# The last 750 destinations of passes 4 to 7: dense units against gathered rows

**Profiler page.** One profiled execution on the slowest core, in us unless ns is written; L12 is line 12 of the kernel. 1 busy time (PEld: TensorE's weight loads), 2 busy tenths in 40 slices (PEclk: granted clock), 3 DMA queues, 4 the chain that ended last, 5 costly groups with the idle time before them and its releaser, 6 DMA issues.

```text
span 2546.2 us, 38385 instructions
## 1 busy us (share of the span) xinstructions
PE 2453.8 (96%) x15567; PEld 1443.8 (57%) x15567; DVE 1301.7 (51%) x3601; ACT 591.8 (23%) x704; POOL 163.6 (6%) x119
## 2 busy tenths in 40 slices
PE   2889999899999999999999999999999999999998
PEld 1778999755555555555555544455555455555555
DVE  7888888568777566676666233332122122212222
ACT  3779999640000111111111000000000000000000
POOL 4000000020000111111111000000000200000000
PEclk9999999999999999999999999999999999999999
DMA  6726222357776666666666565555544545555554
GB/s 179 91 95 85 100 100 103 152 147 241 234 233 214 177 185 195 179 183 190 188 183 177 151 194 150 150 144 139 141 135 137 137 139 136 138 141 151 150 154 111
DMA packets 295436, 396.27 MB, mean 156 GB/s; under 512 B 82392, under 2 KB 282836, under 8 KB 291796
## 3 DMA queue, kind: packets, MB, share of 16 engines
q1 hardware_dynamic: 244104, 326.15, 46.0%
q10 hardware_dynamic: 50348, 65.65, 8.0%
q0 software_dynamic: 800, 1.94, 0.2%
HBM read 343.49 MB, written 50.18 MB: 155 GB/s over the span
## 4 chain that ended last, share of the span: by engine, by line
PE 89%; DVE 3%; DMA 2%; issue 2%; SPq 1%; POOL 1%; DVEq 1%; ACT 1%; POOLq 0%; ACTq 0%
PE PS L1734 83%; PE PS L1925 1%; SPq L547 1%; PE PS L1932 1%; PE PS L1933 1%; DMA HR<-adjacency 1%; DVE TB L990 1%; POOL AT L695 0%; PE PS L1875 0%; PE PS L1930 0%; PE PS L1929 0%; PE PS L1903 0%; PE PS L1888 0%; PE PS L1947 0%; DMA cnt_vec<-CW 0%
## 5 line engine op out<-in xcount | busy, mean ns | idle before, releaser
L1734 PE MATMUL PS<-HR,HN 128*128 128x500 fp8e3 (+1 forms) x5096 | 1058.7, 365 | 0.8 <-DVE AT L1237 0.5
L1734 PE MATMUL PS<-HR,AGN 128*128 128x500 fp8e3 (+1 forms) x4606 | 911.7, 349 | 5.4 <-DMA HR<-adjacency 3.3
L1734 PEld LDWEIGHTS PS<-HR,HN 128*128 128x128 f16 x5096 | 489.1, 97 | 516.1 <-issue 2.9
L1734 PEld LDWEIGHTS PS<-HR,AGN 128*128 128x128 f16 x4606 | 445.0, 97 | 406.7 <-issue 4.3
L1734 PE MATMUL PS<-TB 128*128 128x245 f16 x1250 | 320.4, 275 | 25.9 <-DVE TB L990 16.9
L990 DVE TENSOR_TENSOR TB<-HN,HR 128x1240 f16<-128x1240 f16 x250 | 199.3, 797 | 0.0
L1234 DVE SCALAR_TENSOR_TENSOR AT<-PS,SC,TB 128x384 f32<-128x384 f32 (+24 forms) x50 | 21.6, 472 | 325.0 <-PE PS L1734 316.4
L1597 ACT ACTIVATE SD<-VE 128x4 f32<-128x4 f32 (+1 forms) x39 | 8.1, 207 | 695.7 <-DVE VE L1279 695.7
L1237 DVE TENSOR_SCALAR AT<-PS,SC 128x384 f32<-128x384 f32 (+24 forms) x50 | 21.6, 473 | 282.0 <-PE PS L1734 277.2
L990 DVE TENSOR_TENSOR TB<-iot,HN 128x640 f16<-128x640 f16 x250 | 121.8, 487 | 60.0 <-PE PS L1734 59.2
L1734 PEld LDWEIGHTS PS<-TB 128*128 128x128 f16 x1250 | 123.1, 99 | 49.9 <-DVE TB L990 12.7
(11 more groups left out here) (248 smaller groups left out, 1653.0 us busy)
## 6 DMA issues: line engine op xcount, KB each, us to landing
HR<-adjacency SPq DMA_DIRECT2D x588, 437.5 KB, 3.5
AT<-source_lanes ACTq DMA_DIRECT2D x49, 544.0 KB, 5.0
AT<-in_edge_attr_dram ACTq DMA_DIRECT2D x144, 128.0 KB, 3.2
adjacency<-HN SPq DMA_DIRECT2D x9, 1531.2 KB, 5.4
adjacency<-HR SPq DMA_DIRECT2D x8, 1531.2 KB, 5.7
adjacency<-TB SPq DMA_DIRECT2D x8, 1531.2 KB, 5.7
HR<-adjacency SPq DMA_DIRECT2D x49, 218.8 KB, 2.5
AT<-in_edge_attr_dram ACTq DMA_DIRECT2D x48, 160.0 KB, 4.3
```

What stands on the lines that cost most here:

```text
L1734: return t_.matmul(out_, w, m, start=start, stop=True, skip_group_check=True)
```

**Timings so far.**

- median of 3 runs: 2549.13 us (2548.49 to 2550.88)
- profiled execution: 2547.96 us
- its span: 2546.2 us
- TensorE busy: 2453.8 us (96%), 15567 matmuls
- VectorE busy: 1301.7 us (51%)
- ScalarE busy: 591.8 us (23%)
- GpSimd busy: 163.6 us (6%)
- adjacency slices loaded: 588 of 437.5 KB, 49 of 218.8 KB
- chain that ended last: TensorE 89% of the span, line 1734 alone 83%

**Task.**

```python
src = jnp.concatenate([_s, _d, _loop]); dst = jnp.concatenate([_d, _s, _loop])
_o = jnp.argsort(dst, stable=True)
src = src[_o]; dst = dst[_o]
...
x = _layernorm(x + _L0_gnn_ref(...)); x = _layernorm(x + _L1_gnn_ref(...))
x = _layernorm(x + _L2_gnn_ref(...)); x = _layernorm(x + _L3_gnn_ref(...))
# inside each: 
agg = jax.ops.segment_sum(h[src], dst, num_segments=6250)   # GCN adds a self-loop once more
```

**Patch.** Passes 1 to 3 stay dense. From pass 4 on only the first 11 units (destinations 0 to 5499) are dense. The last 750 destinations (5500 to 6249) are summed from tiles of 128 edges: SyncE stores each unit's split rows to DRAM (512 bytes a node, high and low half side by side), GpSimd fetches the source rows of a tile with one indirect DMA, and TensorE multiplies them with a one-hot of 118 columns that VectorE makes once, in pass 4, and that is kept. There are 111 tiles in 13 batches of 9; batch k stands after piece 14 + 19k/5 of the pass. Self-loops beyond those in the edge list come from 14 further matmuls with the identity. A pass becomes 77 pieces; the sums of the gathered destinations are taken up as two units after pieces 52 and 66.

```diff
-    ALL = PCS * LASTP
+    GPASS = 4
+    NUG = 11
+    PCG = NUG * PIECES
+    NODEG = SD_ * UNITS[NUG][0]
+    SPLITG = 45 * P
+    GTILES = [(g, j) for g in range(NG) for j in range(J)
+              if P * g - MARGIN + PARTS[PART[j]][2] + WIN - PARTS[-1][2] > NODEG]
+    TILESB = 9
+    BATCHES = [GTILES[k:k + TILESB] for k in range(0, len(GTILES), TILESB)]
+    NBT = len(BATCHES)
+    GRING = 4
+    BASE = [PCS * (p - 1) if p <= GPASS else PCS * (GPASS - 1) + PCG * (p - GPASS) for p in range(1, LASTP + 2)]
+    ALL = BASE[LASTP]
...
+    Rd = [nc.dram_tensor(f"split_rows_{k}", (NP, 2 * P), f16).ap() for k in range(2)]
...
+        GSEG = [(NODEG, SPLITG, PS[:, 3072:3584]), (SPLITG, N, PS[:, 3584:4096])]
...
-        SOON = {"turn": {5: 7, 6: 5}}
-
-
         PAIR = 2 * PIECES
 
+        ORDER = [("dense", d) for d in range(7)] + [("rows", 0), ("dense", 7), ("dense", 8), ("rows", 1), ("dense", 9), ("dense", 10)]
+        assert len(ORDER) == NU
+
+        ROWS_END = [52, 66]
+        NEEDB = [max(k for k, ts in enumerate(BATCHES) for g, j in ts
+                     if P * g - MARGIN + PARTS[PART[j]][2] < hi_) + 1 for _, hi_, _ in GSEG]
+
+        def kind(p, u):
+            return ORDER[u] if p >= GPASS else ("dense", u)
+
+        def place(n):
+
+            p = max(p for p in range(1, LASTP + 2) if BASE[p - 1] <= n)
+            return p, n - BASE[p - 1]
+
         def turn_of(n):
-            i = n % PCS
+            p, i = place(n)
             return (i % 2, i // 2) if n < PAIR else divmod(i, PIECES)
 
         def end_of(p, u):
-            return PAIR - 2 + u if p == 1 and u < 2 else PCS * (p - 1) + PIECES * u + PIECES - 1
+            how, d = kind(p, u)
+            if how == "rows":
+                return BASE[p - 1] + ROWS_END[d]
+            return PAIR - 2 + u if p == 1 and u < 2 else BASE[p - 1] + PIECES * d + PIECES - 1
 
         def due(step):
 
             at_ = {}
             for p, lag in LAG[step].items():
                 for u in range(NU):
-                    late = SOON.get(step, {}).get(p, lag) if u == NU - 2 else lag
-                    at_.setdefault(end_of(p, u) + late, []).append((p, u))
+                    at_.setdefault(end_of(p, u) + lag, []).append((p, u))
             return at_
 
         DUE = {step: due(step) for step in LAG}
         ENDS = {end_of(p, u): (p, u) for p in range(1, LASTP + 1) for u in range(NU)}
 
-        NEED = [next(k + 1 for k in range(NU) if BE[k] >= min(QB * (j + 1), NB)) for j in range(PIECES)]
+        GATHERED_AT = {BASE[p - 1] + 14 + 19 * k // 5: (p, k) for p in range(GPASS, LASTP + 1) for k in range(NBT)}
 
         EP = [PCS + 8 + g * (2 * PCS - 12) // (NG - 1) for g in range(NG)]
         LP = [PAIR + 1 + g * (PCS - PAIR - 6) // (NG - 1) for g in range(NG)]
+        HOTS_AT = {BASE[GPASS - 1] + 3 * k + 2: k for k in range(NBT)}
...
-        def blocks(u):
-            return (BE[u - 1] if u else 0), BE[u]
-
-        def slot_cols(u):
-            b0, b1 = blocks(u)
+        def blocks(p, u):
+            how, d = kind(p, u)
+            if how == "rows":
+                return (43, 45) if d == 0 else (45, NB)
+            return (BE[d - 1] if d else 0), 43 if p >= GPASS and d == NUG - 1 else BE[d]
+
+        assert P * 42 < NODEG <= P * 43 and SPLITG - NODEG <= 512 and BE[NUG - 1] == 42
+
+        def need(p, j):
+
+            return max(u for u in range(NU) if blocks(p, u)[0] < QB * (j + 1))
...
+                    for p_, u in DUE["low"].get(n - RING, ()):
+                        if GPASS <= p_ + 1 <= LASTP:
+                            k, (b0, b1) = (p_ + 1) % 2, blocks(p_, u)
+                            sp.wait_ge(s_split, splits(p_, u))
+                            for e, half in enumerate((HI[k], LO[k])):
+                                sp.dma_start(rows(Rd[k])[:, b0:b1, e * P:(e + 1) * P],
+                                             half[:, b0 * P:b1 * P].rearrange("p (b f) -> p b f", f=P)).then_inc(s_rst[k], 16)
+                    sp.wait_ge(s_af[m], n // RING + 1)
                     c_ = SD_ * QB
...
+                def gathered(p, k):
+
+                    q = NBT * (p - GPASS) + k
+                    if q >= GRING:
+                        pool.wait_ge(s_gs, q - GRING + 1)
+                    for e, (g, j) in enumerate(BATCHES[k]):
+                        t = g * J + j
+                        g_.indirect_dma_start(out=GROWS[q % GRING][:, e, :], out_offset=None, in_=Rd[p % 2][:, :],
+                                              in_offset=bass.IndirectOffsetOnAxis(ap=srcI[:, t:t + 1], axis=0)).then_inc(s_gt[q % GRING], 16)
...
-                bias_5()
+                pool.wait_ge(s_eam, NG + 1)
+                for p in range(GPASS, LASTP + 1):
+                    pool.wait_ge(s_rst[p % 2], 16 * 2 * NU * ((p - GPASS) // 2 + 1))
+                    for k in range(NBT):
+                        gathered(p, k)
+                    if p == 6:
+                        bias_5()
...
-                i = end_of(p, u) % PCS
-                dve.wait_ge(s_af[i % RING], slot_turns(i % RING) * (p - 1) + i // RING + 2)
+                n = end_of(p, u)
+                how, d = kind(p, u)
+                if how == "dense":
+                    dve.wait_ge(s_af[n % RING], n // RING + 2)
+                if p >= GPASS and how == "rows":
+                    dve.wait_ge(s_gs, batch_done(p, NEEDB[d] - 1))
...
+                    if p >= GPASS and d == NUG - 1:
+                        dve.wait_ge(s_gs, batch_done(p, NEEDB[0] - 1))
+                        cut = b1 * P
+                        parts.append((c1_, cut, to[:, c1_ - b0 * P:cut - b0 * P], GSEG[0][2][:, 0:cut - c1_], SCG[:, p:p + 1]))
...
+            def tile_hots(k):
+                t0, n, w = BATCHES[k][0][0] * J + BATCHES[k][0][1], len(BATCHES[k]), WIN - PARTS[-1][2]
+                v.tensor_tensor(hot_bytes(k), iot[:, 0:w].unsqueeze(1).to_broadcast([P, n, w]),
+                                dstF[:, t0:t0 + n].unsqueeze(2).to_broadcast([P, n, w]), ALU.is_equal, saturate=False).then_inc(s_gho, 1)
...
-                    p, i = n // PCS + 1, n % PCS
+                    p, i = place(n)
+                    if n == BASE[GPASS - 1]:
+                        v.tensor_scalar(SCG[:, :], SC[:, :, 1], UNIT, None, ALU.mult)
+                        dve.drain()
+                    if n in HOTS_AT:
+                        tile_hots(HOTS_AT[n])
...
-                p, i = n // PCS + 1, n % PCS
-                u, j = turn_of(n)
-                c0_, c1_ = unit_cols(u)
-                y = bank(p, u)[:, 0:c1_ - c0_]
-                m = i % RING
+                p, i = place(n)
+                d, j = turn_of(n)
+                c0_, c1_ = unit_cols(d)
+                y = bank(p, d)[:, 0:c1_ - c0_]
+                m = n % RING
                 hi, lo = HI[p % 2], LO[p % 2]
-                if j == 0 and idx(p, u) >= 3:
-                    pe.wait_ge(s_at, NS_ + idx(p, u) - 2)
+                if j == 0 and dense_index(p, d) >= 3:
+                    pe.wait_ge(s_at, read_from(p, d))
                 if n == 4 * PIECES:
                     pe.wait_ge(s_nrd, 1)
-                if u == 0 or n < PAIR:
-                    pe.wait_ge(s_split, NQ + j + 1 if p == 1 else splits(p - 1, NEED[j] - 1))
-                pe.wait_ge(s_al[m], 16 * (slot_turns(m) * (p - 1) + i // RING + 1))
+                if d == 0 or n < PAIR:
+                    pe.wait_ge(s_split, NQ + j + 1 if p == 1 else splits(p - 1, need(p - 1, j)))
+                pe.wait_ge(s_al[m], 16 * (n // RING + 1))
...
+            def gathered(p, k):
+                q = NBT * (p - GPASS) + k
+                parts = (HI[p % 2], LO[p % 2])
+                if k == 0:
+
+                    if p == GPASS:
+                        pe.wait_ge(s_eae, NG + 1)
+                    pe.wait_ge(s_at, ats(p - 1, NU - 1))
+                    for lo, hi, y in GSEG:
+                        for b, c0, d0, w in own(lo, hi):
+                            for e, part in enumerate(parts):
+                                mm(y[:, d0:d0 + w], part[:, b * P:(b + 1) * P], I16[:, c0:c0 + w], start=d0 + e == 0)
+                pe.wait_ge(s_gho, k + 1)
+                pe.wait_ge(s_gt[q % GRING], rows_gathered(p, k))
+                hots, row = hot_bytes(k), GROWS[q % GRING]
+                for e, (g, j) in enumerate(BATCHES[k]):
+                    first = P * g - MARGIN + PARTS[PART[j]][2]
+                    for lo, hi, y in GSEG:
+                        lo_, hi_ = max(lo, first), min(hi, first + WIN - PARTS[-1][2])
+                        if lo_ < hi_:
+                            for part in (0, P):
+                                last = mm(y[:, lo_ - lo:hi_ - lo], row[:, e, part:part + P], hots[:, e, lo_ - first:hi_ - first])
+                last.then_inc(s_gs, 1)
...
+                    if n in GATHERED_AT:
+                        gathered(*GATHERED_AT[n])
```

(108 more changed lines are left out.)

45 lines of the change are left out of this document (22 added, 23 removed).

**After the run.** The edit saved 2.9% of the run time.

| | before | after |
|---|---|---|
| median | 2549.6 us (2548.49 to 2550.88, 4 runs) | 2476.01 us (2473.43 to 2478.2, 4 runs) |
| profiled execution, its span | 2547.96 us, 2546.2 us | 2478.2 us (the slowest of the 4), 2476.5 us |

The ratio is 0.9711, with a 95% interval of 0.9694 to 0.9728: the kernel became 73.6 us faster.

The account below looks back on a forecast made before the run. TensorE was taken to bound passes 4 to 7: 32.0 us removed less 17.2 added, net 14.8 a pass, 59 in all, gave 2490; plus 3 and 1 us, 2494 us, 8 times in 10 between 2482 and 2535.

Parts of the forecast that it names:

- What bounds the kernel: Passes 4 to 7: TensorE is busy throughout, so work it no longer does comes off the end unless it must wait.
- The price of what is removed: Dense units of destinations 5500 to 6250, passes 4 to 7: 21.0 + 11.0 = 32.0 us a pass less.
- The price of what is added: Tile and self-loop matmuls in passes 4 to 7: 270 a pass at 0.064 us, 17.2 us a pass more.
- The allowance of 4 us: 3 us for a wider last unit and tighter start of the next pass, 1 us for narrow matmuls.
- The gathers: GpSimd, passes 4 to 7: 111 gathers have 185 us, 1.66 us each; at 1.25 to 1.5 us they are hidden.
- The rule behind it: Late gathers delay each pass: at 2.18 us stride, 57 us late a pass, about 2720 us; slower overall: 0.12.
- The slow gathers of the kernel before: Several indirect DMAs took 1.9 us at 50 to 60 us; slow stride throughout held unlikely, as VectorE is mostly idle here.

**Why the prediction was too cautious.**

**What bounds the kernel.** The prediction said that TensorE is the limit in passes 4 to 7 and that its work comes off the end. Right: in the profiled executions TensorE's busy time fell by 73.7 us and the span by 69.7; the median fell by 73.6 us (2549.6 to 2476.01). The 4 us between the first two are idle time of TensorE, mostly longer waits for adjacency slices (6.9 us in all, 3.5 before).

**The price of what is removed.** It was put at 32.0 us a pass, for 98 matmuls of 500 columns and 98 of 250, from busy time over count. From start to next start the trace of the kernel before has 20.7 + 10.5 = 31.2 us. Right to 0.8 us; in groups this long the way of pricing matters little.

**The price of what is added: the step that failed.** The prediction priced 270 small matmuls a pass at 64 ns, 17.2 us, from the busy time of a group of the same shape in the edge stage divided by its count. They cost 11.8 us: 256 tile matmuls (two for each stretch of a tile of 128 edges) at 43.4 ns (11.1 us) and 14 others, for the self-loops, at 50. Three things went into the 64. First, the busy time of a short run of matmuls ends with the pipeline overhang of its last one, about 0.17 us, which the next group overlaps: a run of 16 or 18 then reads as 62 to 64 ns each where the next instruction starts after 52 to 54 ns each; that is about 2.7 us a pass. Second, a matmul of 118 columns in that stage, where the moving operand is 16-bit, took 53.5 ns in the mean, and the new one, with an 8-bit operand, 52.5: about 0.3 us (that the type makes this difference was not tested). Third, half of the new matmuls have 10 to 116 columns, and the price goes with the columns, down to 25 or 26 ns from 56 columns on: about 2.3 us. The sum, 5.3 us a pass and 21 us in all, is the main cause of the miss. The price and its way with the columns were shown on the chip; the split in three is worked out from the traces. In runs on another chip, where the kernel before took 2546.14 us and the kernel after would by its ratio take 2472.6, every tile matmul issued twice made it 2516.82 us, 44.2 us more (64 ns each would have made 65), and every one cut to 59 columns made it 2457.18 us, 15.4 us less.

For the price by columns there is a formula on the Trainium skill's page "TensorE: Matmul & The Clock Gate", section "Back-to-back issue gap": columns/2.4 + 2.5 ns for an isolated matmul, with an issue floor of about 25 ns up to 64 columns. This trace agrees (118 columns would be 51.7 ns by it, an estimate from that page, and the median measured is 51; 25 to 26 measured from 10 to 56 columns). The same section gives about 81 ns a matmul of 128 columns in a stream with weight loads; here every matmul has a weight load of its own, and the stream runs at 51 ns for 118 columns and at 55.5 ns for the 128 columns of self-loop matmuls, so the page and the trace differ and the measurement decides.

For the busy time of a group, the page "Perfetto Trace Analysis" of the Trainium skill says in its section "Identifying the Most-Contended Engine" that the busy share of matmuls is not a good measure of how close a kernel is to the roofline (the best that the engine could do), because "pipelined PE instructions look smaller in the trace". In a short group the trace of the kernel after shows the opposite error: a batch of 18 matmuls of 118 columns in pass 5 is 1.11 us busy, but the next instruction starts 0.94 us after it.

**The allowance of 4 us** for a wider last unit, a tighter start of the next pass and narrow matmuls was mostly not needed: passes 5 to 7 have no wait of TensorE for split rows, and saved 20.0, 19.6 and 18.3 us against 19.4 by the measured prices. The wider last unit cost 0.8 us, at the end of pass 7 alone. The narrow matmuls made it cheaper, not dearer.

**What the prediction put at nothing** is the new row stores in SyncE's order, and transfers beside a large load. In pass 4 TensorE waited 5.36 us for an adjacency slice and then took 5.37 instead of 3.12 us for a piece, at a granted clock of 0.58: 7.6 us together, of which the kernel before had 1.7. It hangs on the fetching: with the gathers left out after the first four batches and the row stores after those ahead of pass 4, the pass took 245.1 instead of 252.9 us, and the kernel 2466.2 instead of 2472.6 us. By the traces about 3.6 us of the 5.36 come from SyncE, which stood 5.2 us before a row store until the rows were split, so that the 3136 KB load and the slices behind it went out late; the rest is transfers that took longer. No run took the two apart. In pass 3, ahead of all gathers, TensorE waited 1.6 us for slices behind the last two of its twelve row stores, where the kernel before has no such wait; in the run without the later fetching, which keeps these stores, it waited 1.9 us. In passes 5 to 7 SyncE stood up to 7.4 us before a store and TensorE waited for no slice, so a stand costs only where the slices have no room left.

**The gathers.** The prediction gave them 1.66 us each and expected 1.25 to 1.5. They ran at 1.25, and the last of pass 5 was issued 49.6 us before TensorE took up its batch. Right. It took a pass for 257 us and the last batch for 200 us into it; passes 5 to 7 were 265 to 267 us long and the batch stood 208 us in, so there was a little more room than it said. The rule behind it, that late gathers put off the last batch and with it the pass, held at a stride of 4.15 us: the kernel then took 3555.24 us (one run), and a pass 533.8 us where the rule gives 535. The slow gathers of the kernel before, at a stride of 2.18 us near 50 us of its time, came back only singly: 20 of 444 took 1.0 to 2.0 us, 13 of these in pass 4. Why they were slow was not tested; that VectorE is mostly idle in these passes, the prediction's reason, was not shown to be it.

**The sum.** For the four passes: 4 x 31.2 removed, 4 x 11.8 added, 5.9 us of new loss in pass 4 (7.6 less the 1.7 that the kernel before waited at the same place), 0.8 us for the wider last unit, and 1.0 us gained by waits for split rows that fell away: 124.8 - 47.2 - 5.9 - 0.8 + 1.0 = 71.9 us. They saved 72.2 us in the profiled executions. With the 1.6 us lost in pass 3 the sum is 70.3, and the spans lie 69.7 us apart. The medians lie 73.6 us apart; the runs of the kernel after differ by up to 4.8 us, and the profiled one is the slowest of them. So the miss is one large term, the added matmuls (21 us too dear), with an allowance that was mostly not needed, and it would have been larger had the losses in passes 3 and 4 not taken back 7.5 us.

**What to carry to other kernels.**

Price a pipelined instruction by the distance from the start of a group to the start of what follows it, not by busy time over count; the shorter the group, the larger the error (64 for 54 ns in groups of 16 or 17). Where a dense product with mostly empty operands is replaced by gathered rows, count columns: small matmuls with weights of their own cost their columns too, down to a floor of 25 ns. Gathers that run beside the limiting engine are hidden as long as their stride times their number fits between the last store that they need and the place of their last batch, but look for large loads that share their stretch of the timeline. And ask what a store with a wait of its own holds up: here it stood in the order of the queue that feeds the limiting engine, and the loads behind it went out up to 3.6 us late.

**What the runs showed of the hardware.**

- A matmul with a 128x128 weight load of its own issued every 51 ns (median) at 118 columns, 34 at 78, and 25 to 26 at 10 to 56 columns, at a granted clock of 1.00; the weight loads added nothing that shows.
- While TensorE stood still for 5.4 us its granted clock fell: 0.83 from 1506 to 1511 us, 0.58 from 1511 to 1517 (5.37 us for a piece that takes 3.12), and 1.00 from 1517 on. With GpSimd slowed down so that gathers were the limit, the clock was 0.77 over a whole pass in which TensorE was busy for 291 of 534 us.
- An indirect DMA of 128 rows of 512 bytes kept GpSimd for 0.94 us in the median (20 of 444 took 1.0 to 2.0) with a gap of 0.30, in four passes in each of which VectorE was busy for 57 to 100 us. With a drain behind it GpSimd stood still for 1.7 us more in the median, up to 5.7.
- Loads behind a store in SyncE's order went out only after it: SyncE stood 5.2 us before a row store, and the slice behind it went out 6.1 us before its use where the five before it had 9.7 to 10.1.
